# The input stage in quarters of TensorE, GpSimd's low part first, and later taps for f and x in the convolution stage

### What does this kernel compute?

```python
# layer 0, input
n = layernorm_over_channels(x) * ln1_w + ln1_b
proj = in_proj_w @ n                     # 64 -> 64 channels
local, glob = split(proj, 2)             # 32 and 32 channels
pooled = mean over pixels of (pre_w @ local + pre_b)
g = sigmoid(gate_w2 @ relu(gate_w1 @ glob + gate_b1) + gate_b2)   # only its mean is used
# ... attention on glob, gating of local, out projection: x1
# layer 0, convolution
t = ffn_in_w @ layernorm_over_channels(x1)
d1, x2 = depthwise3x3(t[:, :192]), depthwise5x5(t[:, 192:])
y = ffn_out_w @ (gelu(d1[:, :128]) * concat(d1[:, 128:], x2))
x = x1 + irfft2(rfft2(8x8 patches of y) * fft_W)
```

### What was edited?

In the input stage two tiles are centred together by four 64x64 matmuls, one for each quarter of TensorE's array, and projected together in the same way. For the second tile of a pair the two images stand swapped between the halves of the partitions after the centring, and stand right again after the projection. A projected tile then holds, for each image, 32 local and 32 global channels, so VectorE copies it with one instruction over 128 partitions and sums with it; the stores are split by image (8 instead of 6 a pack). PSUM holds four centred tiles and two projected ones, the gate's hidden layer shares a bank with one of them. GpSimd takes the low part of the square before the affine step of an earlier tile, and TensorE's order goes by pairs. In the convolution stage VectorE takes f after taps 11 and 13 instead of 9 and 11, and x after taps 14 and 15 instead of 13 and 15.

```diff
@@ -145,8 +145,11 @@
                       ("fn_b", "L1_conv_fn_b"), ("b2", "L1_conv_b2")):
         put(name, column(a[key], 2))
     wi = a["L0_conv_in_proj_w"]
-    put("in_projT", blocks(2, wi[:HALF].T, wi[HALF:].T))
-    put("gate1T", blocks(2, a["L0_conv_gate_w1"].T), row=2 * HALF)
+    put("in_projT", np.concatenate([wi.T, wi.T]))
+    gate1 = np.zeros((2, C, 2, 16), f)
+    for m in range(2):
+        gate1[m, HALF:, m] = a["L0_conv_gate_w1"].T
+    put("gate1T", gate1.reshape(P, 32))
     put("gate1_b", column(a["L0_conv_gate_b1"], 8))
     wide = np.zeros((P, 248), f)
     for n in range(8):
@@ -396,7 +399,8 @@
     per_pair = NPIX // TILE
     PACK = 4
     n_packs = n_tiles // PACK
-    NX, NZ, NO = 3, 3, 3
+    NX, NZ, NO = 3, 4, 3
+    half = lambda m: slice(C * m, C * m + C)
     x_sb = sb("x", [P, NX, PACK, TILE])
     z_sb = sb("z", [P, NZ, TILE])
     proj_sb = sb("proj", [P, NO, ROWS, PACK, GP])
@@ -404,14 +408,14 @@
     g_sb = sb("g", [P, 2, TILE])
     neg_b2 = sb("neg_b2", [P, 1])
     x_in = Slots(k.sem, "x", NX)
-    stored = Slots(k.sem, "stored", NO, per=6)
+    stored = Slots(k.sem, "stored", NO, per=8)
     s_pad, s_proj, s_projc, s_hid, s_hidc, s_gate, s_g1, s_g2, s_g3, s_g4 = [
         k.sem(n) for n in ("pad", "proj", "projc", "hid", "hidc", "gate", "g1", "g2", "g3", "g4")]
-    ps_proj, ps_hid, ps_gate = k.banks[4], k.banks[5], k.banks[6:8]
+    ps_proj, ps_hid, ps_gate = k.banks[5:7], k.banks[5], k.banks[7]
     x, local, glob = k.dram["x"], k.dram["local"], k.dram["glob"]
 
-    NC = 3
-    ps_center, ps_var = k.banks[0:3], k.banks[3]
+    NC = 4
+    ps_center, ps_var = k.banks[0:4], k.banks[4]
     square_sb, hi_sb, lo_sb = sb("square", [P, NC, TILE]), sb("hi", [P, NC, TILE], F32R), sb("lo", [P, NC, TILE], F32R)
     rstd_sb, scaled_sb = sb("rstd", [P, 2, TILE]), sb("scaled", [P, 2, TILE])
     s_center, s_square, s_lo, s_var, s_log, s_rstd, s_scaled, s_z = [
@@ -422,7 +426,7 @@
         def _(sp):
             def load(n):
                 if n >= NX:
-                    sp.wait_ge(s_center, PACK * (n - NX + 1))
+                    sp.wait_ge(s_center, PACK // 2 * (n - NX + 1))
                 i = PACK * n
                 sp.dma_start(x_sb[:, n % NX, :, :].rearrange("p t x -> p (t x)"),
                              pixels(x, 2 * (i // per_pair), 2, ROWS * (i % per_pair), ROWS * PACK)
@@ -435,12 +439,11 @@
                 rows = pixels(local, 2 * p, 2, r, ROWS * PACK).rearrange("p (t r x) -> p r t x", r=ROWS, x=W)
                 g = by_parity(glob, GP)
                 for row in range(ROWS):
-                    sp.dma_start(rows[:, row, :, :], proj_sb[0:64, n % NO, row, :, 1:1 + W]
-                                 ).then_inc(stored.sem_of(n), 16)
                     for m in range(2):
+                        sp.dma_start(rows[HALF * m:HALF * m + HALF, row, :, :],
+                                     proj_sb[C * m:C * m + HALF, n % NO, row, :, 1:1 + W]).then_inc(stored.sem_of(n), 16)
                         sp.dma_start(g[2 * p + m, :, 1 - row, r // 2 + row:r // 2 + row + PACK, :],
-                                     proj_sb[64 + HALF * m:64 + HALF * m + HALF, n % NO, row, :, :]
-                                     ).then_inc(stored.sem_of(n), 16)
+                                     proj_sb[C * m + HALF:C * m + C, n % NO, row, :, :]).then_inc(stored.sem_of(n), 16)
             for n in range(n_packs + 2):
                 if n < n_packs:
                     load(n)
@@ -451,12 +454,16 @@
 
         @block.tensor
         def _(pe):
-            def center(i):
+            def center(j):
+                i = 2 * j
                 pe.wait_ge(x_in.sem_of(i // PACK), x_in.count(i // PACK))
                 if i >= NC:
-                    pe.wait_ge(s_scaled, i + 1 - NC)
-                pe.matmul(ps_center[i % NC][:, :], w("center"), x_sb[:, i // PACK % NX, i % PACK, :],
-                          start=True, stop=True).then_inc(s_center, 1)
+                    pe.wait_ge(s_scaled, i + 2 - NC)
+                for m in range(2):
+                    for d in range(2):
+                        last = pe.matmul(ps_center[(i + d) % NC][half(m ^ d), :], w("center", half(m))[:, half(m)],
+                                         x_sb[half(m), i // PACK % NX, i % PACK + d, :], start=True, stop=True)
+                last.then_inc(s_center, 1)
 
             def variance(i):
                 pe.wait_ge(s_lo, i + 1)
@@ -465,19 +472,24 @@
                 pe.matmul(ps_var[:, :], k.average[:, :], hi_sb[:, i % NC, :], start=True, stop=False)
                 pe.matmul(ps_var[:, :], k.average[:, :], lo_sb[:, i % NC, :], start=False, stop=True).then_inc(s_var, 1)
 
-            def proj(i):
-                pe.wait_ge(s_z, i + 1)
+            def proj(j):
+                i = 2 * j
+                pe.wait_ge(s_z, i + 2)
                 if i > 0:
                     pe.wait_ge(s_projc, i)
-                pe.matmul(ps_proj[:, :], w("in_projT"), z_sb[:, i % NZ, :], start=True, stop=True).then_inc(s_proj, 1)
+                if i % PACK == 0 and i > 0:
+                    pe.wait_ge(s_hidc, i // PACK)
+                for m in range(2):
+                    for d in range(2):
+                        last = pe.matmul(ps_proj[d][half(m ^ d), :], w("in_projT", half(m)), z_sb[half(m), (i + d) % NZ, :],
+                                         start=True, stop=True)
+                last.then_inc(s_proj, 1)
 
             def hidden(n):
                 pe.wait_ge(s_projc, PACK * (n + 1))
-                if n > 0:
-                    pe.wait_ge(s_hidc, n)
                 for t in range(PACK):
                     last = pe.matmul(ps_hid[32 * t:32 * t + 32, :].rearrange("p (r x) -> p r x", x=W),
-                                     w("gate1T", slice(64, P)), proj_sb[64:P, n % NO, :, t, 1:1 + W], start=True, stop=True)
+                                     w("gate1T"), proj_sb[:, n % NO, :, t, 1:1 + W], start=True, stop=True)
                 last.then_inc(s_hid, 1)
 
             def gate(n):
@@ -485,28 +497,30 @@
                 j = n % 16
                 pe.wait_ge(s_hidc, n + 1)
                 if j == 0:
-                    if n // 16 - 1 > 0:
-                        pe.wait_ge(s_g1, n // 16 - 1)
-                pe.matmul(ps_gate[n // 16 % 2][:, :], w("gate2_wide")[:, 120 - 8 * j:248 - 8 * j],
+                    if n > 0:
+                        pe.wait_ge(s_g1, n // 16)
+                pe.matmul(ps_gate[:, :], w("gate2_wide")[:, 120 - 8 * j:248 - 8 * j],
                           hid_sb[:, n % 2, :], start=(j == 0), stop=(j == 15)).then_inc(s_gate, 1)
-            for t in range(n_tiles + 7):
-                if 0 <= t - 6 < n_tiles and (t - 6) % PACK == PACK - 1:
-                    gate((t - 6) // PACK)
-                if 0 <= t - 5 < n_tiles and (t - 5) % PACK == PACK - 1:
-                    hidden((t - 5) // PACK)
-                if 0 <= t - 4 < n_tiles:
-                    proj(t - 4)
-                if 0 <= t - 2 < n_tiles:
-                    variance(t - 2)
-                if t < n_tiles:
-                    center(t)
+            for j in range(n_tiles // 2 + 5):
+                if 0 <= j - 1 < n_tiles // 2:
+                    variance(2 * j - 2)
+                if j < n_tiles // 2:
+                    center(j)
+                if j >= 4 and j % 2 == 0 and j // 2 - 2 < n_packs:
+                    hidden(j // 2 - 2)
+                if 0 <= j - 1 < n_tiles // 2:
+                    variance(2 * j - 1)
+                if 0 <= j - 2 < n_tiles // 2:
+                    proj(j - 2)
+                if j >= 4 and j % 2 == 0 and j // 2 - 2 < n_packs:
+                    gate(j // 2 - 2)
 
         @block.scalar
         def _(act):
             act.preload_act_table_set(LOG_EXP)
 
             def square(i):
-                act.wait_ge(s_center, i + 1)
+                act.wait_ge(s_center, i // 2 + 1)
                 if i >= NC:
                     act.wait_ge(s_var, i + 1 - NC)
                 act.activation(hi_sb[:, i % NC, :], ps_center[i % NC][:, :], ACT.Square)
@@ -526,22 +540,22 @@
                 act.wait_ge(s_pad, 2)
                 if g - 1 > 0:
                     act.wait_ge(s_g4, g - 1)
-                act.activation(g_sb[:, g % 2, :], ps_gate[g % 2][:, :], ACT.Exp, bias=neg_b2[:, :],
+                act.activation(g_sb[:, g % 2, :], ps_gate[:, :], ACT.Exp, bias=neg_b2[:, :],
                                scale=-1.0).then_inc(s_g1, 1)
-            for t in range(n_tiles + 8):
+            for t in range(n_tiles + 10):
                 if 0 <= t - 2 < n_tiles:
                     rstd(t - 2)
...
@@ -550,10 +564,10 @@
                 pool.tensor_tensor(lo_sb[:, i % NC, :], square_sb[:, i % NC, :], hi_sb[:, i % NC, :].bitcast(F32),
                                    ALU.subtract).then_inc(s_lo, 1)
             for t in range(n_tiles + 2):
+                if t < n_tiles:
+                    square_lo(t)
```

(56 more changed lines are left out.)

### What did one profiled run look like?

How to read it: one execution, slowest core, us unless ns; L and a number is a source line. 1 busy time by engine, 2 the same in 40 slices (tenths; PEclk the granted TensorE clock), 3 DMA queues, 4 the chain that set the end, 5 groups by cost and what they waited for, 6 DMA issues and landing times. The chain is left out here.

```text
span 10553.0 us, 172939 instructions
## 1 busy us (share of the span) xinstructions
PE 9722.9 (92%) x58588; PEld 6783.8 (64%) x58588; DVE 7438.7 (70%) x10978; ACT 6438.1 (61%) x10839; POOL 3044.5 (29%) x2693
## 2 busy tenths in 40 slices
PE   8999998998999799999999999999788788889999
PEld 3338996345666477777777777677677677744444
DVE  7772223794444377777777878788799888878887
ACT  6770001666777566565555656665455588878887
POOL 5660000147888200000000000000244344445555
PEclk9999999999999799999999999999899999999999
DMA  5553333469999889888888989898444433368887
GB/s 168 170 170 83 78 78 85 133 197 287 312 311 309 223 218 223 220 218 220 219 218 218 223 218 220 218 227 210 120 161 161 157 148 152 154 184 224 224 224 202
DMA packets 1483978, 2053.46 MB, mean 195 GB/s; under 512 B 116336, under 2 KB 1223536, under 8 KB 1429616
## 3 DMA queue, kind: packets, MB, share of 16 engines
q1 hardware_dynamic: 1483120, 2042.41, 70.6%
HBM read 1195.16 MB, written 779.67 MB: 187 GB/s over the span
## 5 line engine op out<-in xcount | busy, mean ns | idle before, releaser
L1643 DVE SCALAR_TENSOR_TENSOR conv_ffn()_acc<-conv_ffn()_t,all_w,conv_ffn()_acc 128x1024 f32<-128x1024 f32 x2048 | 2509.8, 1276 | 125.8 <-ACT conv_ffn()_acc L1589 125.8
L2001 POOL TENSOR_TENSOR line_attention(row,)_sq<-line_attention(row,)_ct 128x512 f32<-128x512 f32 x256 | 266.1, 1040 | 4493.1 <-ACT line_attention(row,)_ct L1928 4491.1
L1506 PEld LDWEIGHTS psum<-conv_ffn()_win,conv_ffn()_bands 120*96 120x96 f32 x8448 | 1041.0, 171 | 227.4 <-issue 194.7
L1506 PE MATMUL psum<-conv_ffn()_win,conv_ffn()_bands 120*96 120x128 f32 x8448 | 1140.1, 287 | 10.7 <-DMA conv_ffn()_win<-scratch_t 10.7
L1503 PE MATMUL psum<-conv_ffn()_win,conv_ffn()_bands 108*96 108x256 f32 (+1 forms) x3840 | 990.3, 394 | 26.0 <-ACT conv_ffn()_made L1598 26.0
L1598 ACT ACTIVATE conv_ffn()_made<-psum 96x256 f32<-96x256 f32 (+2 forms) x1344 | 500.7, 378 | 749.2 <-PE psum L1506 457.5
L1503 PEld LDWEIGHTS psum<-conv_ffn()_win,conv_ffn()_bands 108*96 108x96 f32 (+1 forms) x3840 | 627.1, 173 | 368.9 <-issue 238.1
L2353 POOL TENSOR_TENSOR ffn()_lo<-ffn()_z,ffn()_stack 64x512 fp32r<-64x512 f32 x512 | 688.8, 1345 | 582.6 <-DVE ffn()_stack L2392 563.4
L653 PE MATMUL psum<-conv_qk,gram()_g 128*128 128x128 f32 x6144 | 756.1, 280 | 10.2 <-DMA gram()_g<-scratch_glob 10.2
L1516 PE MATMUL psum<-all_w,conv_ffn()_h 128*128 128x64 f32 x4096 | 600.9, 310 | 173.2 <-DVE conv_ffn()_h L1654 170.9
L1516 PEld LDWEIGHTS psum<-all_w,conv_ffn()_h 128*128 128x128 f32 x4096 | 585.9, 226 | 219.8 <-DVE conv_ffn()_h L1654 211.7
(11 more groups left out here) (320 smaller groups left out, 22990.8 us busy)
## 6 DMA issues: line engine op xcount, KB each, us to landing
scratch_d<-conv_ffn()_made SPq DMA_DIRECT2D x1024, 96.0 KB, 4.3
conv_ffn()_zx<-scratch_z SPq DMA_DIRECT2D x256, 325.0 KB, 5.9
conv_ffn()_win<-scratch_t SPq DMA_DIRECT2D x640, 121.9 KB
scratch_z<-project_out()_z SPq DMA_DIRECT2D x128, 520.0 KB, 6.3
conv_ffn()_zy<-scratch_z SPq DMA_DIRECT2D x128, 520.0 KB, 6.5
scratch_t<-conv_ffn()_wide SPq DMA_DIRECT2D x128, 520.0 KB, 4.5
scratch_t<-conv_ffn()_wide SPq DMA_DIRECT2D x256, 260.0 KB, 6.2
gram()_g<-scratch_glob SPq DMA_DIRECT2D x256, 258.0 KB, 3.9
```

Of the source, the lines that this page charges most:

```text
L1506: last = pe.matmul(out[:, HW2 * j:HW2 * j + HW2], bands_sb[0:40 * count, matrix], win[0:40 * count, HP * j + e:HP * j + e + HW2], start=(e ...
L1643: dve.scalar_tensor_tensor(acc, window(s, o, t), w("dw3")[:, t:t + 1], acc, ALU.mult, ALU.add).then_inc(s_tap, 1)
```

### What were the times without the change?

| | before |
|---|---|
| median of 3 runs | 10558.85 us (10541.18 to 10558.99) |
| profiled execution | 10555.05 us, its span 10553.0 us |
| TensorE matmuls busy | 9722.9 us (92%) |
| VectorE busy | 7438.7 us (70%) |
| ScalarE busy | 6438.1 us (61%) |
| GpSimd busy | 3044.5 us (29%) |
| granted TensorE clock, mean | 0.959 |
| DMA traffic | 2053.46 MB, 195 GB/s |

### Did it help?

Change in run time: -1.6%.

The kernel takes 10371.12 us after the change (10367.07 to 10404.55), against 10553.79 us for the kernel before beside it: a ratio of 0.9836, 95% interval 0.9813 to 0.9858. That is 183 us less. The forecast was 10340 us, 10240 to 10440.

What follows compares the result with a forecast made beforehand. It took the input stage to be bounded by ScalarE (2.30 us a tile, fullest) and a two-tile ring, the convolution by its ring through h and x. Savings of about 165 and 55 us, less a few, gave -220: 10340 us, range 10240 to 10440.

Steps and rivals of the forecast that it cites:

- Moving f: Convolution stage: taking f at later taps was forecast to gain little by itself; no figure given.
- x saves 0.45 us a strip: Convolution: with one tap between x steps, the second starts near 4531.2, not 4531.65; about 55 us over 128 strips (20 to 90).
- the ring: Convolution: h, back-transform, x, taps, h again; input stage, over two tiles: squares, low part, variance, logarithm, exponential, squares.
- The four 64x64 quarters of TensorE run side by side: Input stage: a pair of tiles centred in the time of one, and projected too; about 1.0 us of TensorE a tile saved.
- A tile of the input stage falls from 3.26 to 2.6 us: Input stage: 0.65 us less for each of 256 tiles, about 165 us saved, between 80 and 240.
- GpSimd's low part of the square first: Input stage: the low part no longer waits behind GpSimd's affine step (0.77 us), which leaves the two-tile ring.
- A few us for the small transfers later: After the input stage: the extra small transfers were forecast to cost a few us.

### Why was the prediction right in total and wrong in both parts?

The total, 10340 us forecast and 10371 measured, held by luck, because two errors nearly cancelled: the input stage gave 79 us where 165 were forecast, and the convolution gave 111 where 55 were, by another cause than the one that was forecast.

**The main cause.** Of the 183 us, 111 come from the convolution, and what paid there is TensorE's clock. Before, TensorE waited 2.09 us for h (VectorE's product of gate and other) in every second strip of 8 rows, and in 61 of 62 of these strips the twelve band matmuls behind the wait ran at 1.2 GHz in part or whole: as a rule they took 2.82 us and not 1.50. With VectorE's x step (the residual sum) at later taps the wait is 1.58 us as a rule, only 31 of the 62 groups are slowed, and the stage's granted clock rises from 0.93 to 0.97. The gain lies in these strips alone: in the mean of the first 120 strips they fell from 32.3 to 30.2 us, while the others went from 28.6 to 29.1. With that wait merely filled by idle matmuls in the kernel before, and nothing moved, the convolution got 156 us shorter (3903.8 to 3747.9 us) at a clock of 0.99. The Trainium skill says of this in "TensorE: Matmul & The Clock Gate", section "What's actually happening": "the default state is throttled, and activity releases the throttle." The trace agrees: more activity in the wait, and 0.99 instead of 0.93. The other 79 us come from the input stage. Its quarter matmuls, VectorE's single copy and the new orders were not all tried apart, so how these 79 us divide among them is open.

**Moving f, the frequency weights, gains little by itself: right, as far as one profile each can tell.** With x alone moved in the kernel before, the convolution took 3794.0 us, with f and x moved 3792.5.

**x saves 0.45 us a strip by shortening the ring (from h through TensorE and x to the next h), times 128: wrong.** The ring did get shorter, but not by that: the wait for h fell by 0.51 us in every second strip and by 0.10 in the others. A strip behind a short wait took 28.6 us in the median before, and 28.1 with x alone moved. That is some 0.3 us a strip, an estimate from these waits, and in sum it did not last: with the long wait filled in both kernels, at a granted clock of 0.99 in both, the convolution was no shorter with x later (3767.5 us) than without (3747.9). The sum left out the clock altogether, though the timeline of the kernel before shows the slow matmuls behind each long wait. It also took for granted that nothing else stood near its limit: ScalarE's waits for the stores of the band results grew from 8 us before to 386 after, and with the wait filled they were 367 us in the kernel before and 624 in the changed one. That these waits took back what x gained is argued from those sums and not shown; whether the stores' latency or the transfers' load sets them was not tried.

**The four 64x64 quarters of TensorE run side by side: right.** Two tiles are centred in 1.09 us, where one took 1.02. The Trainium skill, "TensorEngine Tiling (Array Packing)", section "Overview", counts four independent tiles of 64x64 in the array; these rows agree.

**A tile of the input stage falls from 3.26 to 2.6 us, 165 us in all: the size was wrong, twice.** First, 3.26 was 835 us over 256 tiles and held the stage's head and tail, which stay. From the first centring to the last it was 790.0 / 255 = 3.10 us a tile, which takes 0.16 x 256 = 41 us off the gain. Second, x came late. The load of a pack stands in the transfer queue behind the stores of an older pack, which wait for that pack's projections; at the old pace this was hidden (TensorE waited for x once, at the start), at the new one it was not (42 times in 64 packs). With the loads issued one pack earlier in the changed kernel, all but the first of these waits vanished and the stage got another 41 us shorter. Then a tile takes 670.8 / 254 = 2.64 us, about what was forecast; what sets that pace was not tried. The two terms nearly close the sum: 166 - 41 - 41 = 84 us, and 79 were measured.

**GpSimd's low part of the square first takes the affine step out of the ring: not settled.** With the old order put back in the changed kernel the input stage ended at 780.3 us, against 758.6 and 769.4 in two profiles of the new order: 11 to 22 us later by a single profile, which points the forecast's way and is small.

**A few us for the small transfers later: right.** TensorE waited 5.4 us for the four of them, where it had waited 3.5 us for one. All that stands between the two stages took 7.6 us longer, but in profiles of the same code that stretch varied from 2769.3 to 2783.1 us.

### What carries over to other kernels?

Where TensorE waits regularly, ask what clock it comes back at before pricing the wait: here the wait was 2.09 us, and filling it with matmuls, with no step of h moved, gave 156 us over 62 such strips, 2.5 us each. When a stage gets faster, go through what was only hidden by its old pace, above all loads that stand behind stores in one queue. Take the time of a tile from start to start in the steady part, not from the stage's length over its tiles.

### What was not expected of the hardware?

Idle matmuls, whose result nobody reads, made the kernel before faster by 1.4% (10394.43 us, ratio 0.9860). After the same wait of 1.58 us TensorE sometimes went on at full clock and sometimes fell to half; behind the short waits (0.26 us before, 0.16 after) it did so in none of 63 strips. Convolutions of the same code differed by 30 us from profile to profile (3762.8 to 3792.5 us), and the clock does not account for that: the shortest of three had the most slowed groups, 36 of 62, and the longest 31. ScalarE's waits for the stores of the band results, 204 us in the shortest and 386 in the longest, do go the same way. Differences under some 30 us in this stage can therefore not be read from one profile.
